# Loading, narrow self attention and narrow cross attention as one stage of 32 slots

## The diff under test

load_stage and the two calls of narrow_attention become one stage, narrow_attentions, with 32 slots: 0 to 15 are self attention's, 16 to 31 cross attention's, and pairs count to 16. What reaches over r + 2, r + 3 or n + 3 now goes on from self into cross attention.

The loads are issued in the order of first use. Statistics and roots of x are taken in parts: rows 0 to 3 first (x_stats(0), roots(0)), the other rows later; rows of the second layer norm get their roots inside slots 10 (rows 0 to 7) and 18 (rows 8 to 15), on ACT at the slot's beginning (roots) and on DVE at its end (reciprocal_roots). normalise(r + 3) comes at the end of even slots, where normalise(r + 4) came at the end of odd ones. The two constant() products stand behind project_v(1, 1), and DVE's two row additions behind row_max(0). v of cross attention is projected from cT itself, kv_in and its eight DMAs are gone; less of the cross masks is made in four parts in odd slots 5, 7, 9 and 11.

The diff, cut to its core:

```diff
-LOADED_IN = {"load": ["l0_self", "l0_cross", "l0_mlp"], "l0_mlp": ["l1_first"]}
+LOADED_IN = {"l0_mlp": ["l1_first"]}
...
-            for i in range(PARTS):
-                part = slice(i * NX, (i + 1) * NX)
-                sp.dma_start(core.x[:, part, :], core.dram["x"][part].rearrange("b t d -> t b d")).then_inc(x_in[i], DMA)
-            sp.dma_start(core.cols[:, 0:N_COLUMNS], core.dram["columns"]).then_inc(consts_in, DMA)
-            core.load(sp, "load")
-            sp.dma_start(core.cT[:, :, :], core.dram["ctx_t"].rearrange("(k p) t -> p k t", p=P)).then_inc(core.ctx_in, DMA)
-            sp.wait_ge(consts_in, DMA)
-            if STAGES[0] != "l0_self":
-                sp.wait_ge(core.ctx_in, DMA)
...
-def narrow_attention(core, stage, kind):
+def narrow_attentions(core):
...
+    NR, NU = 2 * NP, 2 * NB
+    PARTS = 4
+    NX = NB // PARTS
...
+        mask = sb("mask", [P, NB + 1, P])
+        less = sb("less", [P, NB + 1, P])
...
-                for p in range(2, NP):
-                    load_context(p)
...
+            load_x(0)
+            sp.dma_start(core.cols[:, 0:N_COLUMNS], core.dram["columns"]).then_inc(consts_in, DMA)
+            core.load_one(sp, SELF, "w_qkv")
+            load_x(1)
+            sp.dma_start(mask[:, 0, :], core.dram["mask_self"]).then_inc(mask_in, DMA)
+            load_x(2)
+            core.load_one(sp, SELF, "w_out")
+            core.load_one(sp, SELF, "row")
+            load_x(3)
+            core.load_one(sp, CROSS)
+            sp.dma_start(core.cT[:, :, :], core.dram["ctx_t"].rearrange("(k p) t -> p k t", p=P)).then_inc(core.ctx_in, DMA)
+            sp.dma_start(mask[:, 1:NB + 1, :], core.dram["mask_cross"].rearrange("b q k -> q b k")).then_inc(masks_in, DMA)
+            core.load_one(sp, "l0_mlp")
+            sp.wait_ge(core.ctx_in, DMA)
...
+            def make_less(i):
+                of = slice(1 + i * NX, 1 + (i + 1) * NX)
+                gp.wait_ge(masks_in, DMA)
+                gp.tensor_scalar(less[:, of, :], mask[:, of, :], MASKED, -MASKED, ALU.mult, ALU.add).then_inc(less_ok, 1)
...
+                if not even and 2 <= r < 2 + PARTS:
+                    make_less(r - 2)
...
+            def rows_in(p, k, at, size):
+                if cross(p):
+                    start = (p - NP) * PT + at
+                    return core.cT[:, k, start:start + size]
+                return hT[:, parity(p), k, at:at + size]
...
+                if p == NP:
+                    core.wait_loaded(pe, CROSS, "w_q", "w_kv")
+                    pe.wait_ge(core.ctx_in, DMA)
...
-            constant()
-            core.wait_loaded(pe, stage, *(["w_qkv"] if self_attn else ["w_q", "w_kv"]))
+            pe.wait_ge(filled, 3)
             ln_transpose(0)
+            core.wait_loaded(pe, SELF, "w_qkv")
+            pe.wait_ge(consts_in, DMA)
             project_k(0)
...
+            constant(0)
+            constant(1)
+            pe.wait_ge(row_ok, 2)
             slots(slot)
...
+            def roots(first, last, stats_done):
+                act.wait_ge(mv_ok, stats_done)
+                act.activation(core.std[:, first:last], core.mv[:, first:last, 1], ACT.Sqrt, bias=core.eps[:, 0:1]).then_inc(root, 1)
+
             def slot(n, r, even):
+                if even and r == 5:
+                    roots(0, HALF_X, NB + HALF_X)
+                if even and r == 9:
+                    roots(HALF_X, NB, NB + NB)
...
+            act.wait_ge(filled, 1)
+            load_sqrt_table(core, act)
+            roots(0, NX, NX)
+            act.wait_ge(consts_in, DMA)
+            for kind in range(2):
+                act.activation(q_bias[:, kind, :], core.col(*bias_q[kind], KC), ACT.Copy, scale=SCALE).then_inc(q_bias_ok, 1)
+            act.wait_ge(q_bias_ok, 2)
             act.wait_ge(made, 1)
             layer_norm(0)
             copy_q(0)
             layer_norm(1)
+            roots(NX, NB, NB)
             copy_v(0)
             copy_q(1)
             layer_norm(2)
             slots(slot)
...
+            def x_stats(i):
+                dve.wait_ge(x_in[i], DMA)
+                for b in range(i * NX, (i + 1) * NX):
+                    dve.bn_stats(first_stats[:, b, :], core.x[:, b, :]).then_inc(first_stat, 1)
+                dve.wait_ge(first_stat, (i + 1) * NX)
+                for b in range(i * NX, (i + 1) * NX):
+                    dve.bn_aggr(core.mv[:, b, :], first_stats[:, b, :]).then_inc(mv_ok, 1)
+
+            def reciprocal_roots(i, first, last):
+                of, done = slice(first, last), i * 5
+                dve.wait_ge(root, i + 1)
+                dve.reciprocal(core.rstd[:, of], core.std[:, of]).then_inc(rstep, 1)
+                dve.wait_ge(rstep, done + 1)
+                dve.tensor_tensor(core.newton[:, of], core.rstd[:, of], core.rstd[:, of], ALU.mult).then_inc(rstep, 1)
+                dve.tensor_scalar(core.std[:, of], core.mv[:, of, 1], EPS, -0.5, ALU.add, ALU.mult).then_inc(rstep, 1)
+                dve.wait_ge(rstep, done + 3)
+                dve.tensor_tensor(core.newton[:, of], core.newton[:, of], core.std[:, of], ALU.mult).then_inc(rstep, 1)
+                dve.wait_ge(rstep, done + 4)
+                dve.scalar_tensor_tensor(core.rstd[:, of], core.newton[:, of], 1.5, core.rstd[:, of],
+                                         ALU.add, ALU.mult).then_inc(rstep, 1)
+                dve.wait_ge(rstep, done + 5)
...
-                if n == 0:
-                    normalise(3)
-                if not even and r + 4 < NP:
-                    normalise(r + 4)
-
-            rstd_vector(core, dve, root, rstep)
+                if even and r == 5:
+                    reciprocal_roots(2, 0, HALF_X)
+                if even and r == 9:
+                    reciprocal_roots(3, HALF_X, NB)
+                if even and r + 3 < NR:
+                    normalise(r + 3)
+
+            x_stats(0)
+            reciprocal_roots(0, 0, NX)
             normalise(0)
-            core.wait_loaded(dve, stage, "row")
-            dve.wait_ge(const_ok, 1)
-            dve.tensor_tensor(out_row[:, :], CTX[:, 0:D], out_row[:, :], ALU.add).then_inc(row_ok, 1)
+            x_stats(1)
+            dve.wait_ge(consts_in, DMA)
             dve.wait_ge(made, 8)
             copy_k(0)
             normalise(1)
+            x_stats(2)
+            x_stats(3)
             dve.wait_ge(mask_in, DMA)
             mask_scores(0)
+            reciprocal_roots(1, NX, NB)
             copy_k(1)
             normalise(2)
             mask_scores(1)
             row_max(0)
+            for kind in range(2):
+                core.wait_loaded(dve, (SELF, CROSS)[kind], "row")
+                dve.wait_ge(const_ok, 2)
+                dve.tensor_tensor(out_row[kind][:, :], CTX[:, kind * D:(kind + 1) * D], out_row[kind][:, :], ALU.add).then_inc(row_ok, 1)
             slots(slot)
```

More of the change, by code:

```diff
@@ L956, in _, with load_x @@
-            core.load(sp, stage)
-            if self_attn:
-                sp.wait_ge(core.ctx_in, DMA)
-            else:
-                for p in range(2, NP):
-                    load_context(p)
+            def load_x(i):
+                part = slice(i * NX, (i + 1) * NX)
+                sp.dma_start(core.x[:, part, :], core.dram["x"][part].rearrange("b t d -> t b d")).then_inc(x_in[i], DMA)
+            load_x(0)
+            sp.dma_start(core.cols[:, 0:N_COLUMNS], core.dram["columns"]).then_inc(consts_in, DMA)
@@ L1041, in project_v @@
                     pe.wait_ge(q_ok, p + 1)
-                    if not self_attn:
-                        pe.wait_ge(kv_loaded[parity(p)], (p // 2 + 1) * DMA)
                 for k in range(KC):
-                    mm = pe.matmul(QV[:, b * D:(b + 1) * D], kv_in[:, parity(p), k, b * P:(b + 1) * P], parts[2][:, k, :],
+                    mm = pe.matmul(QV[:, b * D:(b + 1) * D], rows_in(p, k, b * P, P), (cross_parts if cross(p) else self_parts)[2][:, k, :],
                                    start=(k == 0), stop=(k == KC - 1))
@@ L1113, in slot @@
                 prob_transpose(n, 1)
-                if even and r + 2 < NP:
+                if even and r + 2 < NR:
                     project_q(r + 2, 0)
-                if not even and r + 3 < NP:
+                if not even and r + 3 < NR:
                     ln_transpose(r + 3)
@@ L1166, in copy_q @@
                 for t in range(KC):
-                    done = act.activation(qT[:, parity(p), t, :], QV[:, t * PT:(t + 1) * PT], ACT.Identity, scale=SCALE, bias=q_bias[:, t:t + 1])
+                    done = act.activation(qT[:, parity(p), t, :], QV[:, t * PT:(t + 1) * PT], ACT.Identity, scale=SCALE, bias=q_bias[:, cross(p), t:t + 1])
                 done.then_inc(q_ok, 1)
@@ L1197, in slot @@
                 copy_probs(n, 0)
-                if even and r + 1 < NP:
+                if even and r + 1 < NR:
                     copy_v(r + 1)
@@ L1205, in slot @@
                 copy_probs(n, 2)
-                if even and r + 2 < NP:
```

(13 more changed lines are left out.)

188 lines of the change are left out of this document (78 added, 110 removed).

## The program it belongs to

```python
ln_out = layernorm(hidden_states, ln1_s, ln1_b)
q, k, v = jnp.split(ln_out @ w_qkv + b_qkv, 3, axis=-1)
ctx = merge_heads(attention(split_heads(q), split_heads(k), split_heads(v), ltor_mask))
x = hidden_states + ctx @ w_ao + b_ao
ln_out = layernorm(x, ln2_s, ln2_b)
q = ln_out @ w_q + b_q
k, v = jnp.split(encoder_states @ w_kv + b_kv, 2, axis=-1)
ctx = merge_heads(attention(split_heads(q), split_heads(k), split_heads(v), cross_mask))
x = x + ctx @ w_co + b_co
...
```

## The kernel as it stood

| | us |
|---|---|
| median of 3 runs | 2199.23 |
| lowest, highest | 2198.15, 2201.47 |
| profiled execution | 2204.45 |
| its span | 2202.7 |
| mean granted TensorE clock | 0.955 of full speed |

### Its profile

One profiled execution on the slowest core, in us unless ns is written; L12 is line 12 of the kernel. 1 busy time (PEld: TensorE's weight loads), 2 busy tenths in 40 slices (PEclk: granted clock), 3 DMA queues, 4 the chain that ended last, 5 costly groups with the idle time before them and its releaser, 6 DMA issues. The chain is left out here.

```text
span 2202.7 us, 41115 instructions
## 1 busy us (share of the span) xinstructions
PE 1982.4 (90%) x15672; PEld 1724.6 (78%) x15672; DVE 1282.7 (58%) x2577; ACT 1085.0 (49%) x2926; POOL 529.4 (24%) x359
## 2 busy tenths in 40 slices
PE   5997898798999999999899999999979896888975
PEld 4675676796999999999699999999969884565653
DVE  5886787235555555555565554555533374888883
ACT  3775687563534433443454333433356432466653
POOL 3543554454200000000240000000025323324230
PEclk9998999899999999999999999999989997899986
DMA  4001000400000000002200000000120000000000
GB/s 164 2 2 30 21 11 2 153 1 6 6 6 5 0 5 5 5 5 87 72 6 6 0 5 5 5 5 0 46 69 1 11 29 0 1 6 10 6 10 10
DMA packets 33884, 44.90 MB, mean 20 GB/s; under 512 B 2178, under 2 KB 25828, under 8 KB 33508
## 3 DMA queue, kind: packets, MB, share of 16 engines
q1 hardware_dynamic: 33764, 43.26, 5.8%
HBM read 32.76 MB, written 2.10 MB: 16 GB/s over the span
## 5 line engine op out<-in xcount | busy, mean ns | idle before, releaser
L815 DVE TENSOR_TENSOR w_head_lo<-banks,w_head_hi 128x512 fp32r<-128x512 f32 x128 | 88.2, 691 | 249.3 <-ACT w_head_hi L727 241.7
L781 DVE TENSOR_TENSOR arena<-banks,cols 128x512 f32<-128x512 f32 x128 | 88.5, 692 | 227.3 <-PE banks L118 227.2
L746 ACT ACTIVATE arena<-banks 128x512 f32<-128x512 f32 x128 | 74.7, 595 | 296.4 <-PE banks L605 292.1
L524 POOL TENSOR_TENSOR w_hT_lo<-arena,w_hT_hi 128x512 fp32r<-128x512 f32 x16 | 20.9, 1304 | 821.6 <-ACT w_hT_hi L701 821.6
L739 ACT ACTIVATE arena<-banks,arena 128x129 f32<-128x129 f32 x512 | 180.6, 374 | 39.8 <-DVE arena L795 39.8
L989 POOL TENSOR_TENSOR arena<-arena 128x1024 f32<-128x1024 f32 x64 | 150.3, 2375 | 139.1 <-DVE arena L1248 139.1
L727 ACT ACTIVATE w_head_hi<-banks 128x512 fp32r<-128x512 f32 x128 | 76.4, 597 | 196.6 <-PE banks L615 196.5
L1182 ACT ACTIVATE arena<-arena 128x128 f32<-128x128 f32 x512 | 162.5, 394 | 3.5 <-DVE arena L1257 3.4
L116 PE MATMUL banks<-w_wo_lo,w_head_hi 128*128 128x256 f32 x512 | 148.6, 290 | 1.3 <-DVE w_head_lo L815 1.3
L116 PE MATMUL banks<-w_hT_lo,w_hi 128*128 128x256 f32 x512 | 146.6, 286 | 0.0
L116 PE MATMUL banks<-w_kv_lo,w_hi 128*128 128x256 f32 x512 | 145.2, 284 | 0.2
(11 more groups left out here) (300 smaller groups left out, 5831.0 us busy)
## 6 DMA issues: line engine op xcount, KB each, us to landing
arena<-ctx_t SPq DMA_DIRECT2D x32, 256.0 KB, 2.5
arena<-in_L_xattn_wq SPq DMA_DIRECT2D x8, 512.0 KB, 4.8
arena<-in_L_xattn_wk SPq DMA_DIRECT2D x8, 512.0 KB, 5.9
arena<-in_L_xattn_wv SPq DMA_DIRECT2D x8, 512.0 KB, 7.4
arena<-in_L_xattn_wo SPq DMA_DIRECT2D x8, 512.0 KB, 9.7
x<-in_x SPq DMA_DIRECT2D x4, 512.0 KB, 5.4
arena<-in_L_xattn_w SPq DMA_DIRECT2D x2, 1024.0 KB, 11.2
ctx_t<-in_ctx_t SPq DMA_DIRECT2D x1, 2048.0 KB, 12.5
```

The source lines that it names most:

```text
L746: act.activation(probT[:, b, :, :], bank[5 + b][:, :].rearrange("p (h q) -> p h q", h=HG), ACT.Copy).then_inc(probT_ok, 1)
L781: dve.tensor_tensor(qT[:, h:h + 2, :], bank[use % 2][:, :].rearrange("p (h t) -> p h t", h=2), core.col(bias, g * HG + h, 2)[:, :, None].t ...
L815: dve.tensor_tensor(head_lo[:, two, :], bank[5 + half][:, :].rearrange("p (h t) -> p h t", h=2), head_hi[:, two, :], ALU.subtract).then_in ...
```

## On the chip

The edit saved 1.2% of the run time.

| | before | after |
|---|---|---|
| median, us | 2199.97 (4 runs, 2198.15 to 2201.47) | 2174.16 (4 runs, 2173.88 to 2175.74) |
| ratio | 1 | 0.9883 (0.9869 to 0.9897) |
| profiled execution, us | 2204.45 | 2175.74 |
| its span, us | 2202.7 | 2174.0 |
| mean granted TensorE clock | 0.955 | 0.958 |

The change makes the kernel faster by 25.8 us, 1.2%. The forecast was 2171.3 us with a range from 2165 to 2178: the time lies in the range, 2.9 us above the forecast.

The account below looks back on a forecast made before the run. PE was taken to bound the slots, leaving the middle's drain and fill and the start's loading to win. Terms -4.0 - 25.1 + 1.2 = -27.9 us from 2199.2 gave 2171.3 us, range 2165 to 2178.

Parts of the forecast that it names:

- The middle: Between self and cross attention: drain and fill removed, 25.6 us won, 0.5 given back in the next slot, 25.1 in sum.
- Rival (c): Middle: something of cross attention still waits for the last self rows; half or more of 25.1 stays, 2184 to 2196; chance 0.08.
- The roots: Slots 10 and 18: ACT's square roots with table loads and DVE's reciprocals cost PE two times 0.6, 1.2 us lost.
- Rival (b): Slots 10 and 18: ACT's late copies reach PE whole, 3.4 us a root, 2177 in all; chance 0.14.
- Rival (d): Slots: root stalls or changed order make PE lose its clock again and again; slower than before, 2219 with one each; chance 0.04.
- rule on a drain: Slots 10 and 18: 1.38 us drain beside each table load; four changes would cost 5.5 us more, forecast 2176.8; not adopted.
- The start: Ahead of slot 0: work begins 9.3 us earlier, 5.3 lost to work put in its way, 4.0 us won.
- The first part: Start, up to mask_scores(0): first normalise at 8.6 in place of 17.93, 9.3 us earlier; then two x_stats cost 3.7 us.
- the second set of reciprocal roots costs 1.5 us: Start, DVE behind mask_scores(0): 1.5 us added, so copy_k(1) starts at 35.1 in place of 33.06, in the old clock.
- the constants: Start, PE behind project_v(1): eight matmuls of both constant() products taken at 2.4 us, between 2.0 and 4.1 by clock.
- the row additions: Start, DVE: adding the two rows, with the signal, takes 0.9 us; PE waits for it ahead of project_k(2) and slot 0.
- rival (a): Start: worth nearly all its 9.3 us, as added work finds gaps; 7 to 9 us won, about 2167; chance 0.12.

Follow-up runs that it names:

- e4: The changed kernel with the load stage apart in front again, all roots at once and both constant() products first on PE; 2173.56 us, ratio 0.9894 to before.
- e7: The changed kernel with 12 added swaps of ACT's tables there and back, at the beginning of odd slots 3 to 25; 2210.46 us, ratio 1.0060 to before.
- e6: The changed kernel with 12 added swaps of ACT's tables there and back, at the beginning of even slots 2 to 24; 2175.05 us, ratio 0.9888 to before.
- e2: The changed kernel with both constant() products on PE moved from behind project_v(1, 1) to ahead of ln_transpose(2); 2170.90 us, ratio 0.9880 to before.
- e9: The changed kernel with DVE's second reciprocal roots and normalise(2) ahead of mask_scores(0), both constant() products ahead of scores(1); 2164.77 us, ratio 0.9842 to before.
- e1: The changed kernel with DVE's second set of reciprocal roots moved from behind mask_scores(0) to ahead of it; 2175.09 us, ratio 0.9897 to before.
- e10: The kernel before with self attention's constant() product made twice, added work only; 2199.86 us, ratio 0.9995 to before.

## Afterwards

### Why the prediction was right, and where it was wrong

**The middle: right.** Predicted were 25.6 us won and 0.5 given back, 25.1 in sum. Measured are 25.72 and 0.58, 25.1. The slots pace at 10.11 (even) and 10.32 us (odd) across the old boundary, at clock 1.00, with no wait of PE for w_kv, the context or normalise(8). e4 shows that this part makes the timed gain, to within the 5 us of its interval. Rival (c) falls.

**The roots: right in kind, smaller in size.** 0.65 us for both in place of 1.2. ACT's chain came as it was worked out: in the clock of before the root ends at 142.8 (142.85 forecast), the second load at 144.1 (144.15), and copy_probs(10,0) starts at 147.0 (147.2). PE lost 0.33 a root where 0.4 for ACT and 0.2 for DVE were put down; DVE's 0.2 is the part that wasn't there. Rival (b), 3.4 each, falls. Rival (d) falls for this kernel, since no slot from 1 to 27 loses the clock; its mechanism is real, and e7 shows it: behind waits of PE of 2.16 us the clock fell in nine slots of twelve. In e6 and e7 each load stands at most 0.02 us behind the instruction before it. The Trainium skill's rule on a drain with each change of set ("ScalarE: Activation LUTs", section What ACT_TABLE_LOAD costs), by which the forecast would have been 2176.8, is not borne out by these rows.

**The start: the step that failed.** Predicted were 4.0 us won. Measured are 2.1 in the traces, and by e4 nothing that the timing shows against a start that is left apart, with one more product ahead of it. The first part was better than forecast: normalise(0) at 7.75 rather than 8.6, mask_scores(0) at 20.75 rather than 22.0. Then the step "the second set of reciprocal roots costs 1.5 us" took 4.05, from 22.99 to 27.04. It was priced by a stretch of the earlier trace rows in which POOL passes over no tile of scores, and even there one of the five was held: the tensor_scalar ends with POOL's memset of 128 x 1536 and takes 0.67 us, where the one of 128 x 12 takes 0.16. The change moves them to just behind mask_scores(0), and that is what starts POOL's add_less. What should have been asked of the earlier trace rows is which other engine begins work at the moment where the moved instructions now stand. The trace of before had the effect in sight twice. Its normalise(2), beside the end of add_less(0), took 1.15 us in place of 0.73:

```profile
16.06 1.38 POOL L965 MEMSET arena<- 128x1536 f32 x1 [13.94 <-POOLq L268]
...
16.80 0.67 DVE L392 TENSOR_SCALAR std<-mean_var 128x16 f32<-128x16 f32 x1
...
34.87 1.15 DVE L1229 TENSOR_SCALAR arena<-x,mean_var,rstd 128x256 f32<-128x256 f32 x2
```

The Trainium skill ("SBUF — State Buffer", section Who interferes with whom) says that VectorE and GpSimd share a pair of ports as an exclusive lock, for which a VectorE instruction contends if it has two SBUF inputs and GpSimd reads SBUF, or if it runs in a mode that uses both ports. The traces agree: the two tensor_tensor are held (1.24 and 2.20 us), normalise too (2.43), and the reciprocal of 128 x 12, which lies inside POOL's first pass, is not (0.22). The tensor_scalar of 128 x 12 (0.16) stands where one pass gives way to the next and shows nothing. The prediction didn't weigh this rule.

The error of 2.5 us in this step, less the 1.2 that the first part was better, put copy_k(1) 1.2 us late; with scores(2) at the low clock, 0.94 more, project_v(1) began 1.9 us late. From there on the terms hold within 0.3: the constants took 2.31 (2.4 forecast), and slot 0 started at 42.65 rather than 40.8, 1.9 late. That the constants and the row additions stand in PE's way was foreseen at 3.3 us (2.4 and 0.9), and e2 confirms it: of its 5.8 us, 2.7 are the pace of scores(2) and project_v(1), which leaves 3.1. What was not foreseen is that rival (a)'s 7 to 9 us could be had by moving three steps: e9 starts slot 0 at 34.01, 10.8 us earlier than before, and is 9.4 us faster than after.

**The base.** The sum of the terms was -27.9, the traces differ by 28.7, the timed medians by 25.8. Here the trace of before lost time that its timed runs in the median didn't lose, 4.5 us. Two losses of pace lie in the touched stretch of this trace, and whether the timed runs have them isn't known: project_v(1) at 3.53 us, and the last project_out of cross attention:

```profile
387.77 3.63 PE L1094 MATMUL banks<-arena 128*128 128x256 f32 x8 [2.34 <-DVE arena L1265]
```

It takes 1.99 us in after, and these 1.6 us stand in the account as a gain nobody had forecast. That the sum of the terms lies only 0.8 us from the traces is therefore luck in part: the start fell 1.9 short, and the 1.6, the 0.5 of the untouched code and the 0.6 saved at the roots made up for it. A term taken from a stretch at the low clock should have been given a share of such a loss as doubt. The timed kernel took 2.9 us more than forecast, and the excess of the two profiled executions over their medians differs by 2.9 as well. So the miss in the timed number may be of that kind as much as of the start's; no run tells the two apart.

### What to carry to other kernels

A small instruction that is moved is priced by what the other engine runs at its new place: beside POOL's pass of 2.35 us a tensor_tensor of 0.17 took up to 2.20, and one place earlier it took its 0.17. Side work belongs where its engine waits anyway: the same 2.8 us of ACT were free in even slots and cost 3.1 us in odd ones, and constants that gated slot 0 were free in a gap of PE's. And where a change has two parts, leave one out: here the merged slots carried the gain as far as the timing can tell, and the new start added none to be measured until it was reordered.

### What the runs showed of the hardware

- Beside POOL's tensor_tensor of 128 x 1024 (2.35 us a pass), DVE's tensor_tensor of 128 x 12 with both inputs in SBUF took 1.24 and 2.20 us in place of 0.17, and a tensor_scalar of 128 x 256 2.43 for two in place of 0.73 (e1). Beside POOL's memset of 128 x 1536 (1.38 us) a tensor_scalar of 128 x 16 took 0.67 (before).
- A table load takes 1.28 us and starts at most 0.02 us behind the instruction before; a swap there and back is 2.8 us with nothing more to be seen.
- A wait of PE of 2.16 us inside otherwise full slots was followed by a granted clock of 0.50 in nine cases of twelve (e7). Ahead of slot 0 it isn't as plain: after idles 3.44 and 1.70 us and then runs at 0.50, and e2 idles 1.68 and 1.70 and keeps its pace. But the kernel before and e10 have the same idle time of 1.70 ahead of scores(2), and project_v(1) behind it takes 3.53 in the one and 1.99 in the other. What decides there is open.
- In the first 25 us PE's pace isn't told by its granted clock in the profile: from 15 to 25 us of before it reads 1.00, yet four products of 128 x 256 took 2.04 us there, and eight take 1.99 later. The trace's record of the clock begins at 26.1 us in before and at 14.5 us in after, and PE's products are at half pace up to that point and at full pace behind it.
- The part of the program that no kernel here touched took 1803.0 to 1810.3 us from one execution to another. The first 16 projections took 5.11 to 6.63 us in nine executions with the same instructions up to there.
